# Retention scores of a decoder layer: three split products as one 48-row product, through DRAM

## The diff under test

The split parts of q and k are stored to two DRAM tensors, batch by batch, in the order high, rest, high (q) and high, high, rest (k), and read back so that the three parts of a pair of heads lie on 48 rows. One 48-row matmul then makes what three 32-row matmuls summed in PSUM. Zeros, written once by GpSimd, stand where a head's rows meet the other head's columns. The four masked copies of k are gone. k is read back in 16 transfers a batch, each of 24 rows by 8 runs of 64 bfloat16, so that the 128 weight columns of a matmul lie side by side. The split parts are held for two batches instead of four (q now in `YN`), so that the writers of a batch wait for the store two batches before. VectorE makes the rest of k ahead of `QD`.

```diff
+PAIR_ROWS = 64
+SPLIT_WRITES, SPLIT_READS = 4, 2 + 4 * NPAIR // 2
...
+        qs, ks = [nc.dram_tensor(f"{n}_dram", [NB, P, 3, T], BF16, kind="Internal").ap()
+                  for n in ("qsplit", "ksplit")]
...
+        QS = QT[:].bitcast(BF16).rearrange("p (b g n) -> p b g n", b=2, g=4)
+        KE = BIG[:].bitcast(BF16).rearrange("p (b g c m) -> p b g c m", b=NB, g=4, c=TC)
...
+        def stacked(a, hh=None):
+            at = PAIR_ROWS * a
+            return slice(at, at + 2 * 3 * DH) if hh is None else slice(at + 3 * DH * hh, at + 3 * DH * (hh + 1))
+        def by_chunk(ap):
+            return ap.rearrange("p (c s) -> p c s", s=CS)
+        def by_pair(dram, b, a):
+            return dram[b].rearrange("(a g q) w n -> a (q w) g n", a=2, g=4)[a]
...
+            for b in range(NB):
+                sp.wait_ge(sem("q_ready"), b + 1)
+                sp.wait_ge(sem("qlo_ready"), b + 1)
+                sp.wait_ge(sem("k_ready"), b + 1)
+                sp.wait_ge(sem("klo_ready"), b + 1)
+                sp.dma_start(qs[b, :, 0:2, :], QP[:, b % 2, :, :]).then_inc(sem("splits_stored"), 16)
+                sp.dma_start(qs[b, :, 2, :], QP[:, b % 2, 0, :]).then_inc(sem("splits_stored"), 16)
+                sp.dma_start(ks[b, :, 0:3:2, :], KP[:, b % 2, :, :]).then_inc(sem("splits_stored"), 16)
+                sp.dma_start(ks[b, :, 1, :], KP[:, b % 2, 0, :]).then_inc(sem("splits_stored"), 16)
+                sp.wait_ge(sem("splits_stored"), 16 * SPLIT_WRITES * (b + 1))
+                sp.wait_ge(sem("ke_zero"), b + 1)
+                if b:
+                    sp.wait_ge(sem("stacked"), 16 * SPLIT_READS * b)
+                if b >= 2:
+                    filled(sp, ("s", SB * (b - 1) - 1, HG - 1))
+                for a in range(2):
+                    sp.dma_start(QS[stacked(a), b % 2], by_pair(qs, b, a)).then_inc(sem("stacked"), 16)
+                    for hh in range(2):
+                        for g in range(NPAIR // 2):
+                            sp.dma_start(KE[stacked(a, hh), b, g, :, CS * hh:CS * (hh + 1)],
+                                         by_chunk(by_pair(ks, b, a)[3 * DH * hh:3 * DH * (hh + 1), g])).then_inc(
+                                             sem("stacked"), 16)
...
+            pool.wait_ge(sem("e1_ready"), 3)
+            for b in range(NB):
+                nc.gpsimd.memset(KE[:, b], 0.0).then_inc(sem("ke_zero"), 1)
...
             def scores(u):
-                pe.wait_ge(sem("kexp_ready"), u // SB + 1)
-                pe.wait_ge(sem("kexp_act"), u // SB + 1)
-                pe.wait_ge(sem("qd_ready"), u // SB + 1)
+                b = u // SB
+                pe.wait_ge(sem("stacked"), 16 * SPLIT_READS * (b + 1))
...
-                            for wk, wq in PARTS:
-                                last = nc.tensor.matmul(bank(key)[:, (2 * i + r) * CS:(2 * i + r + 1) * CS],
-                                                        KE[rows32, wk, SC * u + i, 2 * r:2 * r + 2, :].rearrange(
-                                                            "p j s -> p (j s)"),
-                                                        QP[rows32, wq, at], start=(wk == wq == 0), stop=(wk == 1))
+                            last = nc.tensor.matmul(bank(key)[:, (2 * i + r) * CS:(2 * i + r + 1) * CS],
+                                                    KE[stacked(g // 2), b, 2 * (g % 2) + r, c % TC, :],
+                                                    QS[stacked(g // 2), b % 2, 2 * (g % 2) + r,
+                                                       (c % TC) * CS:(c % TC + 1) * CS],
+                                                    start=True, stop=True)
...
+                if b >= 2:
+                    act.wait_ge(sem("splits_stored"), 16 * SPLIT_WRITES * (b - 1))
+                nc.scalar.copy(QP[:, b % 2, 0, :], bank(("q", b))[:]).then_inc(sem("q_ready"), 1)
...
-                for w in range(2):
-                    last = nc.scalar.activation(KE[:, w, TC * b:TC * b + TC, HJ - 1, :],
-                                                KP[:, b % 2, w, :].rearrange("p (c s) -> p c s", s=CS), ACT.Copy,
-                                                scale=const("quad", HJ - 1, 1))
-                last.then_inc(sem("kexp_act"), 1)
...
-                for w in range(2):
-                    for j in range(HJ - 1):
-                        last = ts(KE[:, w, TC * b:TC * b + TC, j, :],
-                                  KP[:, b % 2, w, :].rearrange("p (c s) -> p c s", s=CS), const("quad", j, 1), None, ALU.mult)
-                last.then_inc(sem("kexp_ready"), 1)
```

More of the change, by code:

```diff
@@ L326, in decoder_layer @@
         H2P = HT[:].bitcast(BF16).rearrange("p (b w n) -> p b w n", b=NB, w=2)
-        QP = QT[:].bitcast(BF16).rearrange("p (w n) -> p w n", w=2)
-        KE = BIG[:].bitcast(BF16).rearrange(
-            "p (w c j s) -> p w c j s", w=2, j=HJ, s=CS)
+        QP = YN[:].rearrange("p s c -> p (s c)").bitcast(BF16).rearrange("p (s w n) -> p s w n", s=2, w=2)
+        QS = QT[:].bitcast(BF16).rearrange("p (b g n) -> p b g n", b=2, g=4)
+        KE = BIG[:].bitcast(BF16).rearrange("p (b g c m) -> p b g c m", b=NB, g=4, c=TC)
         KP = YG[:].rearrange("p s c -> p (s c)").bitcast(BF16).rearrange("p (s w n) -> p s w n", s=2, w=2)
@@ L721, in scores @@
                     room(pe, key)
-                    rows32 = slice(32 * g, 32 * g + 32)
                     for i in range(SC):
-                        at = slice(CS * (SC * u + i), CS * (SC * u + i + 1))
+                        c = SC * u + i
                         for r in range(2):
-                            for wk, wq in PARTS:
-                                last = nc.tensor.matmul(bank(key)[:, (2 * i + r) * CS:(2 * i + r + 1) * CS],
-                                                        KE[rows32, wk, SC * u + i, 2 * r:2 * r + 2, :].rearrange(
-                                                            "p j s -> p (j s)"),
-                                                        QP[rows32, wq, at], start=(wk == wq == 0), stop=(wk == 1))
+                            last = nc.tensor.matmul(bank(key)[:, (2 * i + r) * CS:(2 * i + r + 1) * CS],
[3 more added lines that the diff above has]
+                                                    start=True, stop=True)
                     done(key, last)
@@ L750, in retained @@
                 if c % TC:
+                    pe.wait_ge(sem("qd_ready"), b + 1)
                     pe.wait_ge(sem("state_ready"), state_number(c - 1) + 1)
@@ L1082, in _ @@
                 filled(act, ("q", b))
-                nc.scalar.copy(QP[:, 0, toks(b)], bank(("q", b))[:]).then_inc(sem("q_ready"), 1)
+                if b >= 2:
+                    act.wait_ge(sem("splits_stored"), 16 * SPLIT_WRITES * (b - 1))
+                nc.scalar.copy(QP[:, b % 2, 0, :], bank(("q", b))[:]).then_inc(sem("q_ready"), 1)
                 filled(act, ("k", b))
-                if b >= 2:
-                    act.wait_ge(sem("kexp_ready"), b - 1)
-                    act.wait_ge(sem("kexp_act"), b - 1)
                 nc.scalar.copy(KP[:, b % 2, 0, :], bank(("k", b))[:]).then_inc(sem("k_ready"), 1)
@@ L1093, in _ @@
                 nc.scalar.copy(V[:, tiles(b), :], by_tile(bank(("v", b))[:])).then_inc(sem("v_ready"), 1)
-                act.wait_ge(sem("k_ready"), b + 1)
-                act.wait_ge(sem("klo_ready"), b + 1)
-                for w in range(2):
-                    last = nc.scalar.activation(KE[:, w, TC * b:TC * b + TC, HJ - 1, :],
-                                                KP[:, b % 2, w, :].rearrange("p (c s) -> p c s", s=CS), ACT.Copy,
-                                                scale=const("quad", HJ - 1, 1))
-                last.then_inc(sem("kexp_act"), 1)
             def group_rstd(b):
@@ L1331, in _ @@
                 dve.wait_ge(sem("q_ready"), b + 1)
-                tt(QP[:, 1, toks(b)], bank(("q", b))[:], QP[:, 0, toks(b)], ALU.subtract).then_inc(sem("qlo_ready"), 1)
+                if b >= 2:
+                    dve.wait_ge(sem("splits_stored"), 16 * SPLIT_WRITES * (b - 1))
+                tt(QP[:, b % 2, 1, :], bank(("q", b))[:], QP[:, b % 2, 0, :], ALU.subtract).then_inc(
+                    sem("qlo_ready"), 1)
+                filled(dve, ("k", b))
+                dve.wait_ge(sem("k_ready"), b + 1)
+                tt(KP[:, b % 2, 1, :], bank(("k", b))[:], KP[:, b % 2, 0, :], ALU.subtract).then_inc(
+                    sem("klo_ready"), 1)
                 dve.wait_ge(sem("dq_ready"), 1)
@@ L1336, in _ @@
                    DQ[:].unsqueeze(1).to_broadcast([P, TC, CS]), ALU.mult).then_inc(sem("qd_ready"), 1)
[L1337 to L1342, removed]
                 filled(dve, ("kt", b))
@@ L1346, in _ @@
                    ALU.mult).then_inc(sem("kd_ready"), 1)
-                dve.wait_ge(sem("klo_ready"), b + 1)
-                for w in range(2):
-                    for j in range(HJ - 1):
```

(3 more changed lines are left out.)

## The program it belongs to

```python
h = rmsnorm(x, ln1_w)
q = (h @ Wq.T).reshape(Bx, Tx, 16, 8)      # k and v alike
def step(S, qkv_t):
    q_t, k_t, v_t = qkv_t
    S = gamma[None, :, None, None] * S + k_t[..., :, None] * v_t[..., None, :]
    o_t = jnp.einsum('bhd,bhde->bhe', q_t, S)
    return (S, o_t)
y = scan(step, 0, (q, k, v))
y = sigmoid(h @ Wg.T) * group_norm(y)
x = x + y @ Wo.T
```

## The kernel as it stood

| | before |
|---|---|
| median of 3 runs | 339.39 us (337.61 to 340.84) |
| profiled execution, its own time | 338.05 us |
| its span in the trace | 335.9 us |
| PE (TensorE matmul) busy | 257.8 us, 77% |
| DVE (VectorE) busy | 230.6 us, 69% |
| ACT (ScalarE) busy | 146.7 us, 44% |
| POOL (GpSimd) busy | 136.6 us, 41% |
| score matmuls (L727) | 768, 24.4 us busy |
| products with v (L760) | 768, 33.4 us busy |

### One profiled run, no edit

The page is one execution under the profiler, slowest core; times in us unless marked ns, Lnnn a source line. Parts: engine busy times, 40 slices in busy tenths (PEclk is TensorE's granted clock), DMA queues, the critical chain, the costliest instruction groups (busy, mean ns, idle before and its releaser), DMA issues.

```text
span 335.9 us, 7717 instructions
## 1 busy us (share of the span) xinstructions
PE 257.8 (77%) x2983; PEld 197.9 (59%) x2991; DVE 230.6 (69%) x666; ACT 146.7 (44%) x309; POOL 136.6 (41%) x179
## 2 busy tenths in 40 slices
PE   0699999999997889798999997967559998950000
PEld 0377897988996846574677886433346775620000
DVE  2679974889998487869768766777881673230984
ACT  2568557224332167463654543100006666640565
POOL 9127274388888731000002122000077477672330
PEclk9999659999898589999999997899858999995555
DMA  7700000000000380000000124140001000003303
GB/s 222 299 0 2 4 2 3 4 4 2 5 2 4 130 371 2 1 3 0 0 2 13 53 62 127 22 120 1 2 2 31 15 0 9 30 4 122 128 0 125
DMA packets 14835, 16.19 MB, mean 48 GB/s; under 512 B 4016, under 2 KB 12336, under 8 KB 14288
## 3 DMA queue, kind: packets, MB, share of 16 engines
q1 hardware_dynamic: 13520, 14.99, 13.3%
q0 software_dynamic: 1280, 0.71, 0.9%
HBM read 12.14 MB, written 5.64 MB: 53 GB/s over the span
## 4 chain that ended last, share of the span: by engine, by line
PE 34%; DVE 14%; ACT 4%; DMA 2%; issue 2%; POOL 0%; ACTq 0%; SPq 0%; POOLq 0%
PE ring L995 5%; PE ring L987 4%; PE ring L676 3%; PE ring L892 3%; PE ring L878 2%; PE ring L929 2%; PE ybank L987 2%; DVE stats L1475 2%; ACT KD L1263 1%; PE ring L941 1%; PE ybank L892 1%; DVE P L1651 1%; DMA Hb<-ys_dram 1%; ACT HT L1263 1%; DVE PB L1656 1%
## 5 line engine op out<-in xcount | busy, mean ns | idle before, releaser
L636 POOL DMA_INDIRECT VZB<-rows_dram,idx x20 | 20.9, 1045 | 44.2 <-DVE idx L1707 40.0
L760 PE MATMUL ybank<-PB,VZB 128*128 128x64 bf16 x768 | 33.4, 206 | 3.2 <-POOL PB L579 2.7
L760 PEld LDWEIGHTS ybank<-PB,VZB 128*128 128x128 bf16 x768 | 32.4, 109 | 4.4 <-POOL PB L579 3.1
L1153 ACT CAST PB<-P 128x512 bf16<-128x512 f32 x32 | 19.4, 618 | 28.0 <-DVE P L1428 26.2
L617 POOL TENSOR_TENSOR GT<-QD,mv 128x512 f32<-128x512 f32 x3 | 3.1, 1042 | 62.7 <-DVE mv L1478 62.7
L645 POOL DMA_INDIRECT ys_dram<-PB,SM x20 | 22.0, 1099 | 8.7 <-issue 4.6
L727 PE MATMUL ring<-QT,BIG 32*128 32x64 bf16 x768 | 24.4, 197 | 0.8 <-DVE QD L1334 0.8
L727 PEld LDWEIGHTS ring<-QT,BIG 32*128 32x128 bf16 x768 | 23.3, 98 | 2.4 <-issue 1.1
L1428 DVE TENSOR_TENSOR P<-ring,M 128x512 f32<-128x512 f32 x32 | 20.5, 681 | 5.4 <-PE ring L727 5.3
L579 POOL TENSOR_TENSOR PB<-P,PB 128x512 bf16<-128x512 f32 x16 | 20.0, 1247 | 9.9 <-ACT PB L1153 9.1
L1233 ACT ACTIVATE M<-ring,VC 128x320 f32<-128x320 f32 x11 | 5.8, 527 | 41.4 <-PE ring L987 41.3
(11 more groups left out here) (281 smaller groups left out, 681.0 us busy)
## 6 DMA issues: line engine op xcount, KB each, us to landing
BIG<-ew_dram SPq DMA_DIRECT2D x2, 2048.0 KB, 10.2
W<-w_dram SPq DMA_DIRECT2D x1, 1124.0 KB, 8.6
X<-x_dram SPq DMA_DIRECT2D x4, 256.0 KB, 5.7
ys_dram<-X SPq DMA_DIRECT2D x1, 1024.0 KB, 6.4
V<-rows_dram SPq DMA_DIRECT2D x1, 1024.0 KB, 5.8
KD<-ys_dram SPq DMA_DIRECT2D x4, 256.0 KB, 4.5
Hb<-ys_dram SPq DMA_DIRECT2D x4, 256.0 KB, 5.0
out_dram<-HT SPq DMA_DIRECT2D x4, 256.0 KB, 2.3
```

Source lines behind the costliest of these rows:

```text
L636: nc.gpsimd.indirect_dma_start(out=XE[:, pair_slot(r, k), :], out_offset=None, in_=rows, in_offset=bass.IndirectOffsetOnAxis(ap=idx[:, r, ...
L760: last = nc.tensor.matmul(y, VS[:, u % 2, i, wv, r, :], PP[:, wp, HG * (u % 2) + g, at:at + CS], start=(c % TC == 0 and r == wv == wp == 0 ...
L1153: nc.scalar.copy(PP[:, 0, n % 8, :], P32[:, n % 3, :]).then_inc(sem("phi_ready"), 1)
```

## Expected

From about 20 to 110 us TensorE, VectorE and the DMA queue were taken to share the limit. Start 0, first four units about 1 us each, last four almost nothing: 4 us off 339.4, 335.5 us, range 328 to 348.

## Timing with the edit

New time over old: 1.026, so slower.

The changed kernel took 347.19 us in the median of 4 runs (346.36 to 348.34), against 338.83 us for the kernel before (also 4 runs): 1.026 times, with a 95% interval of 1.020 to 1.031. It is slower by about 8.4 us. The profiled execution's span is 345.7 us, against 335.9 us.

The account below looks back on a forecast made before the run.

Parts of the forecast that it names:

- the loads land just when TensorE comes to the scores: First batch's DMA queue: store until 24 us, 18 loads taking 4 to 9 us, done about 33 us as scores begin.
- batch 1's store follows the loads and the last q copy waits for it: DMA queue at the start: store done about 36 us; ScalarE's last q copy, at 32.65 us before, must wait for it.
- VectorE's saving at the start is mostly lost: Start, before masking: six fewer VectorE copies a batch bring almost nothing; first masking stays near 38 us, term 0.
- the first four units gain about 1 us each from shorter scores: Score stage, 32 matmuls instead of 96: about 1 us saved in each of four units, almost nothing in the last four.
- the other side lies at 346 us: Slower case: 128-byte runs cost twice the estimate, loads land near 40 us, masking 7 us late, 346 us; slower given 0.31.

## Looking back

### Why the prediction was wrong

The main cause of the loss is the queue's time for the 16 loads of k in each batch, whose rows land in runs of 128 bytes. Each held the queue for 757 ns; the 18 loads of the first batch took 14.6 us, from 23.94 to 38.49 us. The first masking on VectorE moved from 37.78 to 45.41 us, and since the rest of the retention, from the first masking to the last group statistics, kept its length (75.6 and 75.8 us), the delay of 7.6 us stayed; the measured loss is 8.4 us. With the same loads in runs of 1,024 bytes a load held the queue for 365 ns and the loss shrank from 2.6% to 0.6%; without the loads of k the kernel was 0.8 to 1.7% faster than before.

The forecast was 335.5 us, a gain of 4 us, with a range up to 348 us. Its sum put the start at 0 and the first four units at 1 us of gain each; the start measured 7.6 us of loss, and the units no gain. Its steps:

- **That the loads land just when TensorE comes to the scores, near 33 us: wrong, and this is the step that failed.** It allowed 4 to 9 us for the 18 loads, with 0.33 us for an issue, read from a store of 128 long rows, and 2.9 us for the landing of 2,048 short runs, which is one transfer. The loads took 16 us, from 23.94 to 40.06 us. The 16 loads of k are 16 transfers of 192 short runs on 24 rows each, issued one behind the other, and the queue took 757 ns for each, so TensorE came to the scores at 40 us instead of 33 us. Bytes were not the limit: the DMA engines were 26% busy meanwhile.
- **That batch 1's store follows the loads and the last q copy waits for it: right in kind, wrong in size.** The store was expected to be done near 36 us; ScalarE's copy could start at 42.34 us. With room for all four batches, so that the writers wait for no such store, the first masking came at 40.36 us, so this wait held back about 5 us of the 7.6 us, but freeing it alone brought next to nothing at the end (a span of 345.3 against 345.7 us). The queue needs 18 to 19 us for each batch (stores issued at 20.38, 38.65, 56.49 and 75.51 us), as long as the engines need for its two units (75.8 us for eight). A faster start only runs into the next late load: TensorE then waited 6.96 and 4.65 us for batches 2 and 3.
- **That VectorE's saving at the start is mostly lost, so that the start stays as it was: too mild.** The saving was lost whole, and 7.6 us with it, for the reason of the first step. It was the best part of the change: without the loads of k the first masking came at 33.74 us, 4.0 us before that of the kernel before. It fits the masked copies of k that VectorE and ScalarE no longer make; they were not left out alone.
- **That the first four units gain about 1 us each from shorter scores: not borne out as a gain at the end.** The kernel before with a third of its score matmuls, and no trip through DRAM, was 0.6% faster (0.2% to 1.1%) by one comparison and 0.2% slower by another, and its trace has 75.7 us from the first masking to the last statistics, against 75.6 us. The forecast counted on the 5.34 us that VectorE waits for TensorE ahead of the third unit; with a third of the score matmuls 4.92 us of them are left, because masking starts on the first of four banks of scores (0.91 us behind the first score matmul, then 0.44 us) and the score stage is only the end of what it waits for. VectorE is busy 60 to 63 us of that stretch in every kernel here, and its masking, rests and states follow one another; TensorE's saved 11 us turn into idle time. What exactly holds the stretch at 75 to 76 us was not taken apart further.
- **That the other side lies at 346 us, by short runs at twice their estimate: this is what happened.** It named the late landing near 40 us, the q copy that waits until 44 us and a masking 7 us late (40.06 us, 42.34 us and 7.6 us late). The term that decided between the two sides, the queue's time per load, was in no row that the forecast read, and it deserved a wider estimate. In the kernel before that store of 2,048 short runs held the queue for no longer than other transfers did, so its own queue time would not have warned either:

```profile
L511 SPq DMA_DIRECT2D rows_dram<-SR x1: 360/360/360, 213.6 to 213.6; - x1
```

The Trainium skill, DMA: Bandwidth & Descriptors, section "Why a DMA increments its semaphore by 16 and not by 1", says that one descriptor moves one contiguous run of the last dimension; by that a load of k has 192 descriptors in short runs and 24 in long ones. The traces agree with this count: with long runs the 64 loads of k make 10,752 DMA packets fewer, 168 for each load. The changed kernel, then the same with long runs:

```profile
DMA packets 32368, 22.43 MB, mean 65 GB/s; under 512 B 17456, under 2 KB 29360, under 8 KB 31824
```

```profile
DMA packets 21616, 22.43 MB, mean 66 GB/s; under 512 B 5168, under 2 KB 18608, under 8 KB 21072
```

The queue's time falls with them, from 757 to 365 ns, but not in proportion: eight times the runs cost twice the time. Nor does the number of runs alone decide, since the loads of q, 192 runs of 1,024 bytes on 48 rows, held the queue for 318 to 520 ns, and the store of 2,048 runs of 64 bytes on 128 rows for 360 ns. For a load of k on its 24 rows, short runs are shown to cost twice the time of long ones; what part the number of rows plays, and the direction of the transfer, stays open.

### What to carry to other kernels

Price a burst of small transfers by what one of its kind holds the issuing queue for, times their number, and not by bytes or by one large transfer that happens to have short runs. Look at what stands behind the burst in the same queue: a store that frees a buffer waits as well. And before work is taken off an engine that looks full, cut that work out once and see what it is worth; here two thirds of the score matmuls were worth 0 to 2 us.

### What was not expected of the hardware

The granted clock of TensorE fell when its work was cut in the kernel before. Over the whole span it was 0.854 to 0.865 in the ten runs with a third of the score matmuls, and 0.866 to 0.876 in the 19 runs of the kernel before beside them. In the traces, 70 to 80 us was granted 0.69 of full speed with a third of the score matmuls, a mix of the two levels of 1.2 and 2.4 GHz, after TensorE had waited 1.63 us for VectorE up to 68.23 us; the kernel before had 1.00 there. Kernel before, then with a third of the score matmuls:

```profile
70.00:80.00 10.00, 9.33 (x282) 8.82 (x276) 9.04 (x16) 3.33 (x7) 8.99 (x15) 1.00 0.01 3
```

```profile
70.00:80.00 10.00, 9.37 (x168) 8.59 (x167) 9.32 (x18) 3.28 (x6) 8.75 (x16) 0.69 0.01 2
```

The same 24 products with v took 0.86 us ahead of that wait and 1.49 us behind it:

```profile
64.93 0.86 PE L760 MATMUL ybank<-PB,VZB 128*128 128x64 bf16 x24
...
68.23 0.40 PE L727 MATMUL ring<-QT,BIG 32*128 32x64 bf16 x8 [1.63 <-DVE SR L1448]
...
72.12 1.49 PE L760 MATMUL ybank<-PB,VZB 128*128 128x64 bf16 x24
```

TensorE is as busy with 168 matmuls as with 282. At 27.8 ns each (2.67 us for 96) the 456 matmuls fewer between the first masking and the last group statistics are 12.7 us, and its busy time there fell by only 10.8 us.
